# Row maxima of two attention heads from 64-row products in the two halves of the TensorE array

## The diff under test

The row maxima are formed for both heads of a pair in one step, straight from `q_pair` and `k_pair`. Each product has 64 rows (the high part of q times the high part of k) in place of 128 (both parts of q times the high part of k), head 0 in the array's rows 0 to 63 and head 1 in rows 64 to 127, each with a PSUM bank of its own. Their products are issued one after the other, then the mask products where the diagonal needs them. The five units of a pair p are placed in steps 0, 2 and 4 of slot 2p-3 and steps 0 and 2 of slot 2p-2; before, a head's five units took five steps of slot h-2. The products wait for the high part of q instead of the layout DMAs, and the first score product of a head takes over the wait for those. `row_max` becomes `part_max`, and `causal` is held in a 512-column tile of which the last 192 columns are used as before.

```diff
--- before.py
+++ after.py
@@ -128,7 +128,7 @@
         lat_v0 = sb(att, "lat_v0", [P, 2, P], F16)
         wq = sb(att, "wq", [P, 2, KC, NH * HD], F16)
         wkvu = sb(att, "wkvu", [P, 2, 2 * NH * HD], F16)
-        causal = sb(att, "causal", [P, 3 * BLK], BF16)
+        causal = sb(att, "causal", [P, BANK], BF16)
         tri = sb(att, "tri", [P, BLK], BF16)
         alive_col = sb(att, "alive_col", [P, 1], F32)
 
@@ -148,7 +148,7 @@
             col = sb(pre, "col", [P, P], F32)
             part_no = sb(pre, "part_no", [P, 1], F32)
             alive_row = sb(pre, "alive_row", [P, P], F32)
-            causal_f = sb(pre, "causal_f", [P, 3 * BLK], F32)
+            causal_f = sb(pre, "causal_f", [P, BANK], F32)
             tri_f = sb(pre, "tri_f", [P, BLK], F32)
             top_row = sb(pre, "top_row", [3, 1], F32)
             top_diag = sb(pre, "top_diag", [3, 3], F32)
@@ -272,7 +272,7 @@
                     for i in range(KT):
                         pool.wait_ge(rows_in[i], 16)
                     for h in range(2):
-                        rows = causal_f[BLK * h:BLK * (h + 1), :]
+                        rows = causal_f[BLK * h:BLK * (h + 1), BANK - 3 * BLK:BANK]
 
                         pool.wait_ge(consts_set, IDENT + h)
                         pool.affine_select(out=rows, in_=rows, compare_op=ALU.is_ge, fill=MASKED,
@@ -540,12 +540,24 @@
             AREA = sum(g_width) + sum(g_gap)
             assert AREA == 5 * BANK and all(g_at[n] == BANK * n + BLK for n in range(1, NS))
 
-            MSTEPS = (((0, 0, 256), (2, 512, 256)), ((1, 0, 512),), ((2, 0, 512),), ((3, 0, 512),), ((3, 512, 512),))
+            MSTEPS = (((1, 0, 512),), ((2, 0, 512),), ((3, 0, 512),), ((0, 0, 256), (2, 512, 256)), ((3, 512, 512),))
             NM = len(MSTEPS)
+            MAX_AT = ((-3, 0), (-3, 2), (-3, 4), (-2, 0), (-2, 2))
+
+            def max_units(s, st):
+
+                for m, (ds, dst) in enumerate(MAX_AT):
+                    p, odd = divmod(s - ds, 2)
+                    if dst == st and odd == 0 and 0 <= p < NP:
+                        return [(p, a, m) for a in range(2)]
+                return []
+
+            def unit_number(p, a, m):
+                return 2 * (NM * p + m) + a
             prob = sb(main, "prob", [P, 2, AREA], F32)
             prob_lo = sb(main, "prob_lo", [P, 2, AREA], F16)
-            row_max = sb(main, "row_max", [P, 2, 2 * NQ], F32)
-            row_max_all = sb(main, "row_max_all", [P, 2, NQ], F32)
+            part_max = sb(main, "part_max", [P, 2, NQ, 2], F32)
+            row_max_all = sb(main, "row_max_all", [P, 2, 2, NQ], F32)
             max_row = sb(main, "max_row", [NQ, 2, P], F16)
             rsum = sb(main, "rsum", [P, 2, NQ], F32)
             y_st = sb(main, "y_st", [P, 2, NQ, P], F32)
@@ -692,9 +704,10 @@
                         if h >= 4:
 
                             sp.wait_ge(sc_ps, score_number(h - 4, NS - 1) + 1)
-                        elif h >= 2:
-
-                            sp.wait_ge(mx_ps, NM * (h - 2) + 1)
+                        if h >= 2:
+
+                            sp.wait_ge(laid[a], 64 * (h // 2))
+                            sp.wait_ge(laid2[a], 32 * (h // 2))
                         rows = slice(HD * a, HD * (a + 1))
                         qp, kp = q_pair[rows, pair_ % 2], k_pair[rows, pair_ % 2]
 
@@ -722,7 +735,7 @@
                 def _(pool):
                     pool.memset(v_hi[:, :, :, :, HD:HD + 1], 1.0).then_inc(ones_set, 1)
                     pool.wait_ge(ones_set, 1)
-                    pool.memset(row_max[:, :, :], MASKED).then_inc(floor_set, 1)
+                    pool.memset(part_max[:, :, :, :], MASKED).then_inc(floor_set, 1)
                     pool.wait_ge(floor_set, 1)
                     pool.memset(k2[HD:HD + 1, :, :], ONE_ROW).then_inc(one_row_set, 1)
                     pool.wait_ge(one_row_set, 1)
@@ -790,6 +803,7 @@
                             for a in range(2):
                                 act.wait_ge(laid[a], 64 * (p - 1))
                                 act.wait_ge(laid2[a], 32 * (p - 1))
+                            act.wait_ge(mx_ps, 2 * NM * (p - 1))
                         if kind == "q":
                             ins = act.activation(q_pair[:, par, 0, :], bank, ACT.Copy, scale=Q_SHIFT)
                         if kind == "k":
@@ -894,6 +908,28 @@
                         if kind == "y":
                             ins = dve.tensor_tensor(yT[:, p, 1, :], bank, yT[:, p, 0, :], ALU.subtract)
                         ins.then_inc(job_lo, 1)
+
+                    def maximum(p, a, m):
+                        n = unit_number(p, a, m)
+                        dve.wait_ge(mx_ps, n + 1)
+                        if m == 0 and p >= 1:
+                            dve.wait_ge(mx_comb, 2 * p - 1 + a)
+                        if m == NM - 1 and p >= 2:
+
+                            dve.wait_ge(sc_ps, score_number(2 * (p - 2) + a, MAXIMA) + 1)
+                        bank = ps[:, M_BANK + a, :]
+                        if len(MSTEPS[m]) == 2:
+                            dve.tensor_reduce(part_max[:, a, 0:3:2, 0], bank.rearrange("p (t n) -> p t n", t=2), AX_X,
+                                              ALU.max).then_inc(mx_red, 1)
+                        else:
+                            t, key, w = MSTEPS[m][0]
+                            n_part = 1 - key // BANK if t > 1 else 0
+                            dve.tensor_reduce(part_max[:, a, t, n_part:n_part + 1], bank, AX_X,
+                                              ALU.max).then_inc(mx_red, 1)
+                        if m == NM - 1:
+                            dve.wait_ge(mx_red, n + 1)
+                            dve.tensor_reduce(row_max_all[:, p % 2, a, :], part_max[:, a, :, :], AX_X,
+                                              ALU.max).then_inc(mx_comb, 1)
 
                     def scales():
 
@@ -977,29 +1013,16 @@
                     weight_low(dve, len(MATRICES) - 2)
 
                     dve.wait_ge(ones_set, 1)
+                    dve.wait_ge(floor_set, 1)
                     for par in range(2):
                         dve.tensor_copy(v_hi[:, par, 0, :, HD],
                                         alive_col[:, 0:1].broadcast_to([P, QUAD])).then_inc(alive_set, 1)
 
-                    dve.wait_ge(floor_set, 1)
                     for s in SLOTS:
                         jobs = jobs_of(s)
                         for st in range(STEPS):
-                            if is_head(s + 2) and st < NM:
-                                h, me = s + 2, s % 2
-                                n = NM * h + st
-                                dve.wait_ge(mx_ps, n + 1)
-                                if st == 0 and h >= 2:
-                                    dve.wait_ge(mx_comb, h - 1)
-                                bank = ps[:, M_BANK + n % 2, :]
-                                if len(MSTEPS[st]) == 2:
-                                    dve.tensor_reduce(row_max[:, me, 0:6:5], bank.rearrange("p (t n) -> p t n", t=2),
-                                                      AX_X, ALU.max).then_inc(mx_red, 1)
-                                else:
-                                    t, key, w = MSTEPS[st][0]
-                                    best = 2 * t + key // BANK
-                                    dve.tensor_reduce(row_max[:, me, best:best + 1], bank, AX_X,
-                                                      ALU.max).then_inc(mx_red, 1)
+                            for p, a, m in max_units(s, st):
+                                maximum(p, a, m)
                             if st == 1 and is_head(s - 2):
                                 normalise(s - 2)
                             if st >= 2 and st % 2 == 0 and st // 2 - 1 < len(jobs):
@@ -1013,13 +1036,6 @@
                             if st == 3:
 
                                 weights_step(s)
-                        if is_head(s + 2):
-                            h, me = s + 2, s % 2
-                            dve.wait_ge(mx_red, NM * (h + 1))
-                            if h >= 2:
-                                dve.wait_ge(sc_ps, score_number(h - 2, MAXIMA) + 1)
-                            dve.tensor_reduce(row_max_all[:, me, :], row_max[:, me, :].rearrange("p (t n) -> p t n", n=2),
-                                              AX_X, ALU.max).then_inc(mx_comb, 1)
                         if STEPS // 2 - 1 < len(jobs):
                             job_low(jobs[STEPS // 2 - 1])
                         if s == SLOTS[0]:
@@ -1033,12 +1049,13 @@
                             pe.wait_ge(sc_out, n - 1)
                         if g == MAXIMA:
                             pe.wait_ge(mx_comb, h + 1)
-                            pe.transpose(ps[0:NQ, S_BANK + n % 2, 0:P], row_max_all[:, h % 2, :],
+                            pe.transpose(ps[0:NQ, S_BANK + n % 2, 0:P], row_max_all[:, h // 2 % 2, h % 2, :],
```

(48 more changed lines are left out.)

## The program it belongs to

```python
def reference(x, table, w_kv_down, w_kv_up, w_q, w_out, fast_b, w_fc, w_proj, u, v, gate):   # x: 4 x 1024 tokens
    pos = positions_since_last_separator(x)
    h = take(table, pos)                                   # 4 x 1024 x 256
    # attention: 16 heads of 64, low-rank keys and values
    n = layernorm(h)
    k, v_ = split(n @ w_kv_down @ w_kv_up)                  # rank 128
    q = n @ w_q
    att = einsum('bqhd,bkhd->bhqk', q, k) * 64 ** -0.5
    att = softmax(where(tril, att, -inf))
    h = h + einsum('bhqk,bkhd->bqhd', att, v_).reshape(...) @ w_out
    # feed-forward with ternary weights and a low-rank term
    m = layernorm(h)
    r = maximum(bitlinear(m, w_fc) + gate * (m @ v.T @ fast_b.T @ u.T), 0)
    return h + bitlinear(r * r, w_proj)
```

## Baseline

| | us |
|---|---|
| median of 3 runs (244.24 to 248.7) | 246.11 |
| profiled execution, span of its slowest core (core 7) | 246.2 |
| spans of the eight cores in it | 232.1 to 246.2 |
| TensorE matmul busy | 180.5 (73%) |
| VectorE busy | 168.9 (69%) |
| ScalarE busy | 123.9 (50%) |
| GpSimd busy | 122.3 (50%) |

### Profiler output for the unedited kernel

How to read it: one execution, slowest core, us unless ns; L and a number is a source line. 1 busy time by engine, 2 the same in 40 slices (tenths; PEclk the granted TensorE clock), 3 DMA queues, 4 the chain that set the end, 5 groups by cost and what they waited for, 6 DMA issues and landing times. The chain is left out here.

```text
span 246.2 us, 5416 instructions; the slowest of 8 cores (232.1 to 246.2 us)
## 1 busy us (share of the span) xinstructions
PE 180.5 (73%) x2111; PEld 129.5 (53%) x2111; DVE 168.9 (69%) x358; ACT 123.9 (50%) x222; POOL 122.3 (50%) x149
## 2 busy tenths in 40 slices
PE   0110126448799968998999999999788688968791
PEld 0110023113357736766768677687577578846561
DVE  5140598866987895798898878887774322766455
ACT  2002074434567652664765766667559533245560
POOL 5570300180059995594755676556649940023350
PEclk9999999999999995999999999999999899999999
DMA  4898298025534421124332433244000000000002
GB/s 77 258 127 79 70 240 294 0 44 130 129 85 100 96 56 43 44 56 100 66 75 56 99 84 70 53 89 97 4 3 0 3 0 3 3 0 0 0 4 85
DMA packets 13773, 17.37 MB, mean 71 GB/s; under 512 B 3362, under 2 KB 9778, under 8 KB 13620
## 3 DMA queue, kind: packets, MB, share of 16 engines
q1 hardware_dynamic: 12772, 15.83, 27.1%
q0 software_dynamic: 384, 1.05, 4.4%
q10 hardware_dynamic: 592, 0.15, 0.3%
HBM read 6.51 MB, written 0.52 MB: 29 GB/s over the span
## 5 line engine op out<-in xcount | busy, mean ns | idle before, releaser
L749 POOL TENSOR_TENSOR prob_lo<-prob 128x448 f16<-128x448 f32 (+1 forms) x80 | 76.7, 969 | 52.0 <-ACT prob L828 50.6
L828 ACT ACTIVATE prob<-ps,coef 128x448 f32<-128x448 f32 (+1 forms) x80 | 58.8, 736 | 46.4 <-PE ps L1050 45.7
L1001 DVE TENSOR_REDUCE row_max<-ps 128x1 f32<-128x512 f32 x64 | 43.4, 684 | 10.4 <-PE ps L1069 9.0
L1095 PE MATMUL ps<-v_hi,prob 128*128 128x65 f16 x320 | 39.9, 197 | 2.1 <-POOL prob_lo L749 1.4
L1096 PE MATMUL ps<-v_lo,prob 128*128 128x64 f16 x320 | 39.8, 195 | 0.0
L1050 PE MATMUL ps<-q,k 65*128 65x512 f16 (+7 forms) x128 | 35.9, 292 | 0.0
L1047 PE MATMUL ps<-q,k 128*128 128x512 f16 (+7 forms) x128 | 34.9, 291 | 0.7 <-DMA q<-max_row 0.7
L1095 PEld LDWEIGHTS ps<-v_hi,prob 128*128 128x128 bf16 x320 | 31.2, 100 | 7.8 <-POOL prob_lo L749 1.5
L1098 PE MATMUL ps<-v_hi,prob_lo 128*128 128x65 f16 x256 | 33.7, 195 | 0.0
L1063 PE MATMUL ps<-k,q 128*128 128x512 f16 (+1 forms) x96 | 31.1, 352 | 2.2 <-DVE row_max L996 1.7
L1096 PEld LDWEIGHTS ps<-v_lo,prob 128*128 128x128 bf16 x320 | 29.8, 100 | 5.0 <-issue 0.4
(11 more groups left out here) (218 smaller groups left out, 418.0 us busy)
## 6 DMA issues: line engine op xcount, KB each, us to landing
k<-k_pair SPq DMA_DIRECT2D x48, 128.0 KB, 2.4
q<-q_pair SPq DMA_DIRECT2D x48, 64.0 KB, 2.1
wkvu_f<-L_attn_w_kv_up SPq DMA_DIRECT2D x1, 1024.0 KB, 14.0
wq_f<-L_attn_w_q SPq DMA_DIRECT2D x1, 1024.0 KB, 23.7
wpr_f<-L_ffn_w_proj SPq DMA_DIRECT2D x1, 1024.0 KB, 8.2
wo_f<-L_attn_w_out SPq DMA_DIRECT2D x1, 1024.0 KB, 11.4
wfc_f<-L_ffn_w_fc SPq DMA_DIRECT2D x1, 1024.0 KB, 13.7
resid<-emb SPq DMA_DIRECT2D x2, 256.0 KB, 9.4
```

Source lines behind the costliest of these rows:

```text
L749: pool.tensor_tensor(prob_lo[:, h % 2, span], prob[:, h % 2, span], prob[:, h % 2, :].bitcast(BF16)[:, 2 * span.start + 1:2 * span.stop:2] ...
L828: act.activation(prob[:, h % 2, g_at[g]:g_at[g] + g_width[g]], ps[:, S_BANK + n % 2, 0:g_width[g]], ACT.Exp, bias=coef[:, 3:4], scale=coef ...
L1001: dve.tensor_reduce(row_max[:, me, best:best + 1], bank, AX_X, ALU.max).then_inc(mx_red, 1)
L1095: pe.matmul(dst, p_hi, v_hi[:, par, kt, a, :], start=(kt == 0), stop=False)
```

## A guess before measuring

The prediction took TensorE to bound the heads' stage. A saving of 6.8 us, less 1.5 for later copies and 0.5 for the start-up, gave 4.8 us net and 241.3 us, with 8 chances in 10 for 237.8 to 245.6 us.

## Timing with the edit

The kernel now needs 4.1% more time.

The change made the kernel slower: 256.42 us (median of 4 runs, 254.6 to 259.39) against 245.85 us before, a ratio of 1.041 with a 95% interval of 1.034 to 1.048. The forecast was 241.3 us. Every kernel here also has slower executions, in which the cores of one die run longer at a lower granted clock; the ratios leave them out, and a trace with such a die is read on a core of the other.

A forecast was written before the change was run, and what follows sets the result against it.

The forecast's parts named there:

- TensorE sets the pace of the heads' stage: Heads' stage, slowest core: TensorE is busy 70.4 of 72 us and sets the pace, VectorE second at 61.8 us.
- The saving of 0.95 us per pair of heads: Row-maximum products on TensorE: two heads' halves stream together, 1.16 us instead of 2.1; about 6.8 us on the path.
- 1.5 us for low-part copies that come later: VectorE's queue: reductions come in twos, so low-part copies behind them come up to 0.6 us later; 1.5 us allowed.
- Start-up, 0.5 us net for five more reductions: VectorE by the end of slot 0: 20 reductions instead of 15, 3 us more, mostly given back; 0.5 us net.
- The way to the other side: Slow case: halves do not overlap, TensorE saves nothing, bunched reductions and fuller start-up cost 2 us: 248 us.

## Looking back

### Why the prediction was wrong

The measured cause: in the changed kernel VectorE makes the two row-maximum reductions of a step before the low-part copy of a finished projection, and TensorE stands still for that copy's bank; before, one reduction stood in front of it. With nothing changed but the copy moved ahead of the reductions, the kernel took 244.5 us instead of 256.4, level with the 245.9 of before (ratio 0.994, 0.986 to 1.003). And the saving on TensorE, on which the forecast rested, does not exist: full-height products in place of the halves, with that order, took 245.0 us. The forecast was 241.3 us, with a range of 237.8 to 245.6.

**TensorE sets the pace of the heads' stage: right for the kernel before, and it stopped being so.** In a window of 72 us of this stage TensorE went from 70.4 busy us to 67.7. The time lost was neither engine's work but a wait between two in-order queues.

**The saving of 0.95 us per pair of heads: wrong, it is nil.** The forecast let the two heads' products stream in pairs and so counted 6.8 us less on the path; this term was its core. The two halves stream side by side as assumed, 0.21 us for two products of 512 columns. But weights for another height are not loaded ahead: 0.10 us are lost before each unit and 0.11 behind it, which makes 0.42 us, the price of two full-height products. The same price without any pairing: 64-row products alone in the kernel before, with as many columns streamed, lengthened the pair of slots from 15.58 to 17.58 us, 0.20 us for each of ten units. And with the order mended, halves and full-height products took 15.63 and 15.66 us for a pair of slots. I had priced products by their columns and not the switch between heights; the kernel before has no 64-row product from which to read it. The Trainium skill (TensorE: Matmul & The Clock Gate, "The mechanism") lets loads overlap products in flight where row groups differ. A full-height load and a half share rows, and these traces show such a load starting only with its own product.

**1.5 us for low-part copies that come later: the right mechanism, four times too small.** The forecast had the copies up to 0.6 us later, one reduction, and 1.5 us for all of it. The first copy of a pair's keys came 0.9 us later (1.97 us behind ScalarE's part in place of 1.06), and TensorE, in order, needs that bank at a fixed place in its program. It stood still for 0.25, 0.51 and 0.84 us, 1.60 us per pair of heads, and the pair of slots grew from 15.58 to 17.07 us. Mending the order only in the start-up slots left 17.07 us and 250.5 us; mending it everywhere gave 15.63 us and 244.5 us. So this term was 6 us. The sum should also have had the wait of VectorE itself: it idles until the maxima's products arrive, with the copy ready behind them.

**Start-up, 0.5 us net for five more reductions: wrong, about 6 us.** On a core without a late start the maxima of head 0 came 7.1 us later (52.0 to 59.1). The first products of the first q projection start at 38.9 us before and at 39.3 in the change, so 6.7 us arise in between. I had counted 3 us of additional reductions and set idle time against them. The rows of the changed kernel's TensorE, core 4, show waits instead:

```profile
44.44 0.39 PE L1146 MATMUL ps<-latT,wkvu 128*128 128x512 f16 x1
46.58 0.94 PE L1141 MATMUL ps<-xT,wq 128*128 128x512 f16 x3 [1.74 <-DVE k_pair L901]
...
54.15 0.49 PE L1153 MATMUL ps<-wkvu,latT 128*128 128x256 f16 x3
56.69 0.49 PE L1153 MATMUL ps<-wkvu,latT 128*128 128x256 f16 x3 [2.05 <-DVE v_lo L905]
```

TensorE waits 1.74 and 2.05 us for two low-part copies, each behind a pair of reductions. From the first q projection to head 0's maxima, windows of core 3 of the kernel before, of the changed kernel and of the one with the copy first (the clock is the third number from the end):

```profile
42.00:53.90 11.90, 9.60 (x53) 4.56 (x54) 7.69 (x16) 5.09 (x8) 1.75 (x3) 1.00 0.57 123
```

```profile
42.03:60.55 18.52, 11.72 (x62) 4.88 (x62) 11.95 (x23) 5.05 (x8) 1.76 (x3) 0.91 0.36 85
```

```profile
41.51:55.32 13.81, 10.48 (x62) 4.58 (x62) 11.44 (x23) 5.05 (x9) 1.75 (x3) 1.00 0.55 129
```

Here 4.7 of the 6.6 us more were the order (18.5 against 13.8), and 1.9 us are left for the additional work put in front and for the rest of the placement (13.8 against 11.9). The medians of all eight cores are 12.1, 19.8 and 14.1 us.

A lower granted clock came on top on most cores. Window of core 4 of the changed kernel:

```profile
40.00:60.00 20.00, 15.42 (x63) 5.56 (x62) 12.14 (x23) 5.37 (x9) 1.05 (x2) 0.68 0.33 76
```

0.68 of 2.4 GHz is the mean of a stretch spent about two thirds at the lower level of 1.2 GHz. TensorE was busy 0.72 of the 2 us from 44 to 46 us, and from 48 to 54 us it was granted 0.50 to 0.51. But cores 3 and 5, with the same waits (1.74 and 2.05 us on both), kept 0.91 and took 18.5 us; the other six had 0.69 to 0.77 and took 18.9 to 20.1. So the clock was worth up to 1.6 us here, and why it fell on six cores and not on two stays open.

**The way to the other side.** The forecast's slow case was 248 us, by halves that do not overlap. They do overlap, and yet save nothing; and the queue order, which I had as a small deduction, was worth 12 us. The three terms (the saving, the later copies, the start-up) missed by 6.8, 4.5 and 5.5 us, 16.8 in all, where 15.1 lie between 241.3 and 256.4. The forecast also lacked a gain: from head 12 to head 15 the change takes 2.4 us less (24.66 to 22.28 us on core 4), since the last pair's row maxima come a slot earlier; full-height products with the copy first take 21.5 us there, so it is not the halves. This is also why the kernel with the copy first is level with the one before although its head 0 comes later.

### What to carry to other kernels

Where two in-order engines hand banks to and fro, ask of each step not how much work an engine has but what stands at the head of its queue when the other needs something. Two reductions in front of a copy cost 12 us here; placing first what another engine waits for gave it all back. And price products of part of the array's height together with the full-height ones around them: a short run of half-height products in full-height work pays about 0.2 us for the two changes, so at 512 columns a single pair only breaks even.

### What the runs showed of the hardware

A change of height between neighbouring products is not free: 0.10 us before and 0.11 us behind 64-row products among 128-row ones, whether one product or a pair of halves. With 64-row products alone in the kernel before, a single one of 512 columns started at 143.48 us and the next product at 143.80, for 0.21 us of streaming. A product of 65 rows among those of 128 shows nothing of this (136.28 to 136.50 us for 512 columns in the changed kernel). The two halves of the array, with a bank each, do stream at the same time: two products of 512 columns were under way for 0.39 us together, one alone for 0.38.
